# The decay exponent of a log-linear attention block: from two GpSimd passes to one ScalarE pass

**Profiler page.** The page is one execution under the profiler, slowest core; times in us unless marked ns, Lnnn a source line. Parts: engine busy times, 40 slices in busy tenths (PEclk is TensorE's granted clock), DMA queues, the critical chain, the costliest instruction groups (busy, mean ns, idle before and its releaser), DMA issues.

```text
span 32347.8 us, 281600 instructions; the slowest of 8 cores (31776.3 to 32347.8 us)
## 1 busy us (share of the span) xinstructions
PE 16035.9 (50%) x68300; PEld 6952.5 (21%) x68300; DVE 10726.5 (33%) x31285; ACT 3860.8 (12%) x8289; POOL 4035.6 (12%) x4349
## 2 busy tenths in 40 slices
PE   2201222456464555888832112224465645557888
PEld 1101112112122112333310001112122221123333
DVE  3334556243433222111133345552433333221111
ACT  1000000111010111111100000001110101111111
POOL 0034332000000000111100233330000000001111
PEclk7555555757667555798865555556567675558999
DMA  1032221204033001354420331121032330013455
GB/s 45 12 33 13 15 13 11 68 6 79 28 71 65 1 1 39 50 67 61 58 52 13 31 16 12 12 12 58 18 68 39 54 81 1 1 34 53 66 67 67
DMA packets 1479361, 1205.56 MB, mean 37 GB/s; under 512 B 1163162, under 2 KB 1168796, under 8 KB 1468820
## 3 DMA queue, kind: packets, MB, share of 16 engines
q0 software_dynamic: 1123632, 645.90, 19.5%
q1 hardware_dynamic: 354212, 541.66, 5.2%
HBM read 1211.80 MB, written 348.65 MB: 48 GB/s over the span
## 4 chain that ended last, share of the span: by engine, by line
PE 44%; DMA 18%; DVE 17%; issue 8%; ACT 5%; POOL 5%; SPq 1%; DVEq 1%; another core or an unknown queue 0%; ACTq 0%; POOLq 0%; PEldq 0%
DMA A<-sc_gc 8%; PE pb L572 6%; PE pb L607 6%; PE pb L576 6%; POOL A L1702 2%; PE pb L1814 2%; ACT A L796 2%; DMA sc_v<-A 2%; POOL A L1700 2%; DVE A L1749 2%; PE pb L792 2%; PE pb L812 2%; PE pb L735 2%; PE pb L791 2%; PE pb L1323 1%
## 5 line engine op out<-in xcount | busy, mean ns | idle before, releaser
L572 PE MATMUL pb<-A 128*128 128x512 bf16 x8192 | 2057.3, 397 | 299.1 <-DMA A<-m_wu 299.1
L1814 PE MATMUL pb<-A 128*128 128x64 bf16 x7680 | 1151.3, 212 | 1993.8 <-DVE A L1788 1882.6
L607 PE MATMUL pb<-A 128*128 128x512 bf16 x8192 | 1882.5, 396 | 421.1 <-DMA A<-m_wd 421.1
L576 PE MATMUL pb<-A 128*128 128x512 bf16 x8192 | 2039.3, 394 | 0.0
L1715 PE MATMUL ptp<-c_eye,A 128*128 128x128 bf16 x1024 | 129.5, 307 | 3777.4 <-POOL A L1702 3613.0
L590 DVE TENSOR_TENSOR A<-A 128x512 bf16<-128x512 bf16 x1024 | 435.1, 425 | 3631.6 <-ACT A L586 3631.6
L1749 DVE TENSOR_SCALAR A<-A 128x128 bf16<-128x128 bf16 x7680 | 1484.8, 266 | 7.2 <-issue 2.9
L812 PE MATMUL pb<-A 128*128 128x65 bf16 x4352 | 704.6, 214 | 1448.6 <-ACT A L796 634.8
L1776 DVE TENSOR_TENSOR A<-A 128x128 bf16<-128x128 bf16 x1024 | 271.2, 265 | 3176.7 <-ACT A L1772 3170.0
L1814 PEld LDWEIGHTS pb<-A 128*128 128x128 bf16 x7680 | 796.5, 105 | 2348.5 <-issue 2180.5
L796 ACT ACTIVATE A<-pb 128x512 bf16<-128x512 f32 x1280 | 764.2, 597 | 3847.1 <-PE pb L792 3847.1
(11 more groups left out here) (332 smaller groups left out, 25928.1 us busy)
## 6 DMA issues: line engine op xcount, KB each, us to landing
out<-A POOLq DMA_DIRECT2D x512, 256.0 KB, 4.0
A<-sc_gc POOLq DMA_DIRECT2D x256, 256.0 KB, 9.9
A<-sc_xn1fm POOLq DMA_DIRECT2D x16, 4096.0 KB, 16.3
A<-m_wg POOLq DMA_DIRECT2D x256, 256.0 KB, 4.6
A<-m_wu POOLq DMA_DIRECT2D x256, 256.0 KB, 5.6
A<-m_wd POOLq DMA_DIRECT2D x16, 4096.0 KB, 25.6
A<-sc_fx SPq DMA_DIRECT2D x252, 256.0 KB, 3.1
A<-f_w1a POOLq DMA_DIRECT2D x176, 256.0 KB, 4.5
```

The source lines that it names most:

```text
L572: last = e.matmul(pg[:], wslot[:, k * 128:(k + 1) * 128], xw[:, k * 2048 + tc * 512: k * 2048 + (tc + 1) * 512], start=(k == 0), stop=(k = ...
L576: last = e.matmul(pu[:], wslot[:, 1024 + k * 128: 1024 + (k + 1) * 128], xw[:, k * 2048 + tc * 512: k * 2048 + (tc + 1) * 512], start=(k = ...
L607: last = e.matmul(py[:], h_sb[:, k * 2048 + tt * 128: k * 2048 + (tt + 1) * 128], xw[:, k * 1024 + dc * 512: k * 1024 + (dc + 1) * 512], s ...
L1814: return e.matmul(pb_, a_s, vtm[:, j * 2048 + h * 64:j * 2048 + h * 64 + 64], start=st, stop=sp)
```

**Old kernel.**

| what | before |
|---|---|
| median of three runs | 32,394.85 us (32,180.24 to 33,136.07) |
| the profiled execution's own time | 32,349.55 us |
| its span on the slowest core | 32,347.8 us |
| busy: TensorE / VectorE / ScalarE / GpSimd | 16,035.9 / 10,726.5 / 3,860.8 / 4,035.6 us |
| share of the chain that ended last: waits for the `gc` loads (`A<-sc_gc`) | 8% |
| GpSimd's two passes over the exponent (lines 1763 and 1764), 1,024 heads | 478.4 + 418.2 us busy |
| ScalarE's exponential (line 1772), 1,024 heads | 310.2 us busy, 2,881.9 us idle before |

**Computes.**

```python
gc = jnp.cumsum(g, axis=1).transpose(0, 2, 1)
causal = jnp.tril(jnp.ones((T, T), bool))
diff = jnp.where(causal, gc[:, :, :, None] - gc[:, :, None, :], -jnp.inf)
decay = jnp.exp(diff)
lvl = fenwick_level_map(T, NL)
lam_ts = jnp.take_along_axis(lam.transpose(0, 2, 1, 3), lvl[None, None], axis=3)
qk = jnp.einsum('btgn,bsgn->bgts', Cm, Bm)
qk = jnp.repeat(qk, H // G, axis=1)
att = qk * decay * lam_ts
y = jnp.einsum('bhts,bshp->bthp', att, v) + D_res
```

**Patch.** The causal bias and the subtraction are dropped. In their place ScalarE computes `Relu(gcc - gb)`, with `gcc` the column and `gb` the broadcast `gc`, and then the exponential of its negative. Where s > t the result is 1 in place of 0; the multiplication by `LF`, which is zero there, follows as before. A group's broadcast buffer is now released by ScalarE's counter (`sc`). The transposes of heads 0 to 15 no longer wait for GpSimd's half of the level weights (`gpb`).

```diff
@@ -1653,8 +1653,7 @@
     mk._l0ac_gb_free = gb_free
     t_qk_tab = getattr(mk, "_l0ac_t_qk", None) or [0, 0]
     mk._l0ac_t_qk = t_qk_tab
-    esc_free = [0, 0, 0, 0]
-    gpe = mk.sem("gp_eb")
+
     t_ltp_prev = [getattr(mk, "_l0ac_t_ltp", 0)]
     sl = getattr(mk, "_l0ac_sl", 0)
 
@@ -1680,7 +1679,7 @@
             hb_g = ebc[:, g * 512:(g + 1) * 512]
             gsrc = d["sc_gc"][4 * g:4 * g + 4, i * 128:(i + 1) * 128].rearrange("(o g) t -> o g t", o=1).broadcast_to([128, 4, 128])
             mk.load(hb_g.rearrange("p (g t) -> p g t", g=4), gsrc, q="gpsimd", sem="ld_gb", serialize=True,
-                    wait=[(gpe, gb_free[g])])
+                    wait=[(sc, gb_free[g])])
             t_gb_tab.append(mk.sem("ld_gb").n)
         lsl = lamsl[:, i * 512:(i + 1) * 512]
         def mk_lbuild(h0, h1):
@@ -1714,7 +1713,8 @@
                     h = wv2 * 8 + h2
                     last = e.transpose(mk.ptp[:, h2 * 128:(h2 + 1) * 128], LT[:, h * 128:(h + 1) * 128], C["eye16"][:])
                 return last
-            mk.op("tensor", ltp, wait=[(dv, dv.n), (gpb, gpb.n)] + ([(ev, ev.n)] if (i > 0 or wv2 > 0) else []), inc=[mm.inc()])
+            wl = [(dv, dv.n)] + ([(gpb, gpb.n)] if wv2 >= 2 else [])
+            mk.op("tensor", ltp, wait=wl + ([(ev, ev.n)] if (i > 0 or wv2 > 0) else []), inc=[mm.inc()])
             def lev(e, wv2=wv2):
                 last = None
                 for h2 in range(8):
@@ -1757,21 +1757,19 @@
             s_ = sl % 16
             sl += 1
             a_d = asc[:, s_ * 128:(s_ + 1) * 128]
-            def ebuild(e, h=h, i=i, hb=hb):
-                gcc = colsT[:, GCL + i * 32 + h:GCL + i * 32 + h + 1].broadcast_to([128, 128])
-                dst = e32[:, (h % 4) * 128:(h % 4) * 128 + 128]
-                mk.fen(e, e.tensor_tensor(dst, hb[:, (h % 4) * 128:(h % 4) * 128 + 128], C["causbias_fm"][:], ALU.add))
-                return e.tensor_tensor(dst, dst, gcc, ALU.subtract)
-            wb = [(mk.sem("ld_gb"), t_gb), (sc, esc_free[h % 4])]
+            def eexp1(e, h=h, i=i, hb=hb):
+                gcc = colsT[:, GCL + i * 32 + h:GCL + i * 32 + h + 1]
+                return e.activation(e32[:, (h % 4) * 128:(h % 4) * 128 + 128], hb[:, (h % 4) * 128:(h % 4) * 128 + 128],
+                                    AF.Relu, bias=gcc, scale=-1.0)
+            wb = [(mk.sem("ld_gb"), t_gb)]
             if i == 0 and h == 0:
                 wb.append((ld, t_ld0))
-            mk.op("gpsimd", ebuild, wait=wb, inc=[gpe.inc()])
+            mk.op("scalar", eexp1, wait=wb, inc=[sc.inc()])
             if h % 4 == 3:
-                gb_free[g] = gpe.n
+                gb_free[g] = sc.n
             def eexp(e, h=h, s_=s_, a_d=a_d):
-                return e.activation(a_d, e32[:, (h % 4) * 128:(h % 4) * 128 + 128], AF.Exp)
-            mk.op("scalar", eexp, wait=[(gpe, gpe.n), (mm, slot_mm[s_])], inc=[sc.inc()])
-            esc_free[h % 4] = sc.n
+                return e.activation(a_d, e32[:, (h % 4) * 128:(h % 4) * 128 + 128], AF.Exp, scale=-1.0)
+            mk.op("scalar", eexp, wait=[(sc, sc.n), (mm, slot_mm[s_])], inc=[sc.inc()])
             def dmul(e, h=h, i=i, a_d=a_d, qkb=qkb):
                 mk.fen(e, e.tensor_tensor(a_d, a_d, qkb[:, i * 128:(i + 1) * 128], ALU.mult))
                 return e.tensor_tensor(a_d, a_d, LF[:, h * 128:(h + 1) * 128], ALU.mult)
```

**Estimate beforehand.** GpSimd's in-order queue was taken to bound each block's start. Loads and waves, first blocks, builds side by side and heads summed as 32,350 - 1,920 + 100 + 150 - 250 = 30,430 us, range 30,050 to 30,950.

**Outcome.** The edit saved 3.7% of the run time.

The changed kernel is 3.7% faster: 31,027.01 us (median of 10 runs, 30,939.15 to 31,949.08) against 32,370.42 us (10 runs of the kernel before, 32,031.28 to 33,136.07). The ratio is 0.963, 95% interval 0.9582 to 0.9678. The profiled execution took 30,970.41 us, its span 30,968.2 us. In some executions of either kernel the cores of one die run at a lower clock, and those are left out of the ratio and of the times of the experiments.

A forecast was written before the change was run, and what follows sets the result against it.

The forecast's parts named there:

- The loads leave the pause: Between two blocks of the attention core: issuing the broadcast loads during the heads takes 59 us a block off the path.
- The two builds side by side: At a block's start: GpSimd's mask build now runs beside VectorE's, charged with 5 us a block, 150 us.
- Two transpose waves earlier: Before a block's first multiply: two of four transpose-and-copy waves no longer wait, some 5 us a block saved.
- The first blocks: First blocks of the attention core: heads too short to hide eight loads, so 100 us of the gain is taken off.
- The heads: Heads of the attention core: without GpSimd's traffic some 0.25 us for each of 1,024 heads, 250 us back.
- A table load for each Relu and Exp: On ScalarE: 2,048 table loads of 1,283 ns, 2,630 us; all exposed gives 33,060 us; doubted, slower given 0.02.

**Why the prediction was right in kind and wrong in size.**

The prediction was 30,430 us with a range of 30,050 to 30,950 us; measured were 31,027 us. The direction and the mechanism held, and the gain was about 1,340 us instead of 1,920 us. The main cause of the gain is that the eight serial broadcast loads moved out of the pause between two blocks into the heads of the block ahead: moved alone, they shortened the attention core by 1,344 us, where the whole change shortened it by 1,384 us. The main cause of the shortfall is that VectorE and GpSimd, which now build the mask (the level weights of the diagonal tile) at the same time, block each other: the build takes 73.3 us, where GpSimd's part takes 52.6 us alone.

**The loads leave the pause: right.** GpSimd issues them in order in front of its mask build. They held it up by 59 us in the block that was read. In the kernel after, the last load is issued 9 us before the heads of the block ahead end, and the pause, from the heads' end to the next block's first multiply, fell from 123.2 to 85.2 us. Shown from both sides: the kernel before with only the loads moved to SyncE's queue, issued during the heads, took 31,115.87 us, and its attention core 3,255 us in the first batch, against 3,913 before and 3,257 after the change. The changed kernel with its loads held until the heads' end took 32,345.52 us. So the move of the passes from GpSimd to ScalarE mattered in the main because it let GpSimd issue the loads during the heads.

**The two builds side by side, charged with 5 us a block: the step that failed.** The forecast took GpSimd's build at the 54 us that it needed alone. Before, the loads had kept the two builds apart: VectorE's 31.4 us ran while GpSimd waited for loads. The change removed that wait and made them meet. From the seventh block of the first batch on, VectorE's build takes 73.3 us and GpSimd's ends about 1 us before it. The build goes in rounds, in each of which either engine does one multiply and one addition; in a round of 10.12 us these four operations take turns, and their times alone sum to 10.69 us. Two runs separate this from a reason outside the two builds. With GpSimd's build put behind VectorE's, the operations were back at 2.56 and 1.36 us on VectorE, 3.21 and 3.56 us on GpSimd, and the pause was 91.0 us against 85.6 (these two, and the pauses that follow, run to the second multiply). With all of it on VectorE, the build took 52.9 us, the pause 65.1 us, and the kernel 30,227.94 us. So the meeting costs about 20 us a block (73.3 us, where GpSimd's build took 52.6 us alone), and 5 us had been charged. Together with the two waves below that makes a pause of 85.2 us to the first multiply, in place of the forecast's 64 us (123.2 - 64 + 5).

The Trainium skill, page "SBUF — State Buffer", section "SBUF: two separate sides", says that VectorE and GpSimd share one pair of ports under an exclusive lock: whoever starts first holds it for the whole instruction, and the other one is blocked, when VectorE's operation has two inputs in SBUF and GpSimd's reads SBUF. The trace agrees: the mask operations have two inputs each, and the round of 10.12 us is what turns would make it, less about 0.14 us at each handover ((10.69 - 10.12) / 4).

**Two transpose waves earlier, worth 5 us a block: they did not come, for the same reason.** The first two waves no longer wait for GpSimd, but VectorE's own build ends last (in one block at 3871.48 us, GpSimd's at 3870.26 us), so all four waves still follow both builds. In the kernel with the builds apart two waves did run early, and there the stretch from the last build's end to the second multiply was 6.8 us in place of 12.2 us. So the size of 5 us was right.

**The first blocks, 100 us off for heads too short to hide eight loads: about half of it.** The pauses of the second to the sixth block of the first batch were 115 to 85 us and stand 44 us in sum above the later 85.6 us; in the second batch it is 8 us. What they would cost without the meeting of the builds no run shows. The first block's pause stayed at 179 us, for its loads have no heads in front of them.

**The heads, 250 us back once GpSimd's passes no longer run beside them: right in sum, in part by luck.** They fell from 1,865 to 1,750 us in the first batch, 230 us for both. The forecast took it all from the multiplies that scale earlier tiles, of which ten took 1.94 us beside GpSimd's passes and 1.71 us without. These multiplies gave only 120 us (1,484.8 to 1,365.1 us busy); the two multiplies of the diagonal tile, which the forecast left out, gave 109 us (562.3 to 452.9).

**The sum with the failed steps put right.** The forecast for the pauses was 1,920 - 100 - 150 = 1,670 us for two batches; measured were 541 us in the first batch and 613 us in the second, 1,154 us, that is 516 us less. With that, and 230 us in place of 250 us for the heads, 30,430 us becomes 30,966 us; the profiled execution took 30,970 us.

**A table load for each Relu and Exp, which would have made the kernel slower: it did not come.** The kernel after shows the same two loads of 1,283 ns beside its exponential as the kernel before, and none at Relu's line. The Trainium skill, page "ScalarE: Activation LUTs", section "Table sets: the hidden batching unit", says that cheap functions such as relu are in every table set; the trace agrees with those two loads.

**What to carry to other kernels.**

Ahead of the removal of a wait, look at what it kept apart: an engine that was held up by a load may, when freed, run into another engine that it never met before. Elementwise work that is split between VectorE and GpSimd should be timed side by side, since here the split took 73.3 us where VectorE alone needed 52.9. Where an engine's queue holds loads and compute in one order, the place of the loads in that order can be worth more than the compute itself: here the move of the loads alone shortened the core by 1,344 us, and the whole change by 1,384 us.

**What the hardware showed that was not expected.**

A blocked instruction counts as busy. Both engines look full in the stretch of the mask build of the kernel after, though the work alone would fill less than half of that for VectorE (the stretch and its length in us; busy us and instructions of PE, PEld, DVE, ACT and POOL; granted TensorE clock; DMA share and GB/s):

```profile
4244.20:4317.50 73.30, 0.00 (x0) 0.00 (x0) 71.84 (x17) 0.00 (x0) 70.12 (x14) 0.50 0.03 14
```

VectorE shows 71.84 us of its 73.30 us, and the same work took it 31.4 us alone. Over the whole kernel its two repeated mask operations rose from 877 to 1,910 us busy (573.0 + 304.2 to 1,056.3 + 853.5); the shorter multiplies in the heads took back 229 us of that, and the page shows 811 us more in all. Mean durations that grow while the instruction count stays are the sign. The same is seen in one instruction at the end of the heads, line 1852, which took 0.28 us in the kernel with the builds apart, and 1.32 us in the kernel after, where it met GpSimd's first build operation.

GpSimd's two small passes per head had slowed VectorE too, only less: the two multiplies of a head took 265 and 284 ns on average before, 266 and 284 ns with only the loads moved to SyncE, and 217 and 225 ns once the passes were gone.

Multiplies that take one tile and scale it by a column are held up as well. In the kernel with the builds apart, the eleven of a block's first head ran beside GpSimd's build; in the kernel after, GpSimd's build was done by then. The timeline of either, first the builds apart:

```profile
3845.30 17.63 DVE L1749 TENSOR_SCALAR A<-A 128x128 bf16<-128x128 bf16 x11
```

```profile
3871.40 1.87 DVE L1749 TENSOR_SCALAR A<-A 128x128 bf16<-128x128 bf16 x11
```

The 17.63 us lay inside the pause, where VectorE then idled for 41.66 us more, and cost nothing there.
